# Transfers in phases of four units: SyncE's order of stores and loads in a block-attention kernel

## What was changed

SyncE's loop is cut into four phases of four units. In a phase it first stores four units, each half as it is kept, and then loads the four units that take their slots, each half once its slot's store has landed. Loads of units 8 to 11 follow the store of unit 3, loads of units 12 to 15 that of unit 7; the last two phases have only stores. Nothing else differs.

```diff
+    PHASE = 4
...
-            for u in range(UNITS):
-                for h in range(HALVES):
-                    sp.wait_ge(out_kept, kept_before(u, h + 1))
-                    store(u, h)
-                ahead = u + SLOTS - 1
-                for h in range(HALVES):
-                    if SLOTS <= ahead < UNITS:
-
-                        sp.wait_ge(out_stored[ahead % SLOTS][h], times(ahead - SLOTS))
-                        load(ahead, h)
+            for first_unit in range(0, UNITS, PHASE):
+                phase = range(first_unit, first_unit + PHASE)
+                for u in phase:
+                    for h in range(HALVES):
+                        sp.wait_ge(out_kept, kept_before(u, h + 1))
+                        store(u, h)
+                for u in phase:
+                    if u + SLOTS < UNITS:
+                        for h in range(HALVES):
+
+                            sp.wait_ge(out_stored[u % SLOTS][h], times(u))
+                            load(u + SLOTS, h)
```

## The program it belongs to

```python
y = jnp.einsum('oc,bchw->bohw', w_ptg, x) + b_ptg[None, :, None, None]      # 64 -> 48 channels
y = jnp.pad(y, ...)                                                        # 504 -> 512
y = pixel_unshuffle(y, 8)                                                  # one token = 8x8 pixels
...                                                                        # blocks of 4x4 tokens
sa = jax.nn.softmax(jnp.einsum('bik,bjk->bij', qn, qt), axis=2)            # 16 x 16 in each block
o = jnp.einsum('bij,bjc->bic', sa, g)
...                                                                        # back to pixels
out = jnp.einsum('oc,bchw->bohw', w_out, o) + b_out[None, :, None, None]    # 16 -> 64 channels
return out + x
```

## Where the time went without the edit

| what | before |
|---|---|
| median of three runs | 215.45 us |
| profiled execution, its own time | 216.14 us |
| its span, slowest core (all cores) | 214.6 us (206.8 to 214.6) |
| TensorE busy | 179.6 us (84%), mean granted clock 0.944 |
| VectorE / ScalarE busy | 138.6 / 79.4 us |
| DMA: moved, mean rate | 66.61 MB, 310 GB/s |
| a load of 1,024 KB, issue to landing (median) | 20.7 us |
| a store of 1,024 KB, issue to landing (median) | 23.4 us |
| DMA share of the chain that ended last | 58% |
| end of VectorE's last residual add | 203.88 us |

### One profiled run, no edit

How to read it: one execution, slowest core, us unless ns; L and a number is a source line. 1 busy time by engine, 2 the same in 40 slices (tenths; PEclk the granted TensorE clock), 3 DMA queues, 4 the chain that set the end, 5 groups by cost and what they waited for, 6 DMA issues and landing times.

```text
span 214.6 us, 5316 instructions; the slowest of 8 cores (206.8 to 214.6 us)
## 1 busy us (share of the span) xinstructions
PE 179.6 (84%) x2085; PEld 57.9 (27%) x2087; DVE 138.6 (65%) x240; ACT 79.4 (37%) x158; POOL 0.9 (0%) x9
## 2 busy tenths in 40 slices
PE   6498979999999999999969999999947999776200
PEld 1123232323232323232313232323302323332000
DVE  0004428798888888888837786968790588776900
ACT  2054525344444435353522434344412555310000
POOL 1000000000000000000000000000000000000000
PEclk9999999999999999999997999999985999999755
DMA  5999999999999999999999999999999999999970
GB/s 156 238 307 320 322 333 336 344 328 331 412 289 210 306 320 280 285 335 334 270 346 298 297 311 339 323 296 356 337 315 318 408 348 345 345 350 325 372 304 27
DMA packets 9527, 66.61 MB, mean 310 GB/s; under 512 B 1184, under 2 KB 1312, under 8 KB 5408
## 3 DMA queue, kind: packets, MB, share of 16 engines
q1 hardware_dynamic: 9504, 66.28, 94.5%
HBM read 33.25 MB, written 33.03 MB: 309 GB/s over the span
## 4 chain that ended last, share of the span: by engine, by line
DMA 58%; PE 19%; DVE 10%; issue 3%; SPq 2%; ACT 1%; DVEq 1%; ACTq 0%
DMA out<-X 45%; PE PS L336 13%; DMA X<-x 10%; DVE X L292 8%; DMA par<-params 3%; PE PS L383 2%; PE PS L348 2%; PE PS L367 1%; DVE OF L280 1%; DVE GT L275 1%; SPq L159 1%; SPq L156 1%; ACT QKG L208 1%; PE PS L354 0%; DVEq L43 0%
## 5 line engine op out<-in xcount | busy, mean ns | idle before, releaser
L336 PE MATMUL PS<-X,par 128*32 128x512 f32 (+1 forms) x768 | 98.6, 619 | 8.0 <-DMA X<-x 4.0
L292 DVE SCALAR_TENSOR_TENSOR X<-PS,par,X 128x512 f32<-128x512 f32 (+1 forms) x128 | 85.3, 729 | 0.8 <-PE PS L383 0.8
L213 ACT ACTIVATE QKG<-PS,par 128x512 f32<-128x512 f32 (+1 forms) x84 | 57.1, 681 | 72.7 <-PE PS L336 72.6
L383 PE MATMUL PS<-OF,par 32*128 32x512 f32 (+1 forms) x256 | 37.3, 647 | 5.4 <-DVE X L292 4.5
L275 DVE STREAM_TRANSPOSE GT<-QKG 128x1024 f32<-128x1024 f32 x16 | 19.9, 1245 | 30.4 <-ACT QKG L213 28.5
L336 PEld LDWEIGHTS PS<-X,par 128*32 128x32 f32 x768 | 19.6, 112 | 62.9 <-issue 61.4
L280 DVE STREAM_TRANSPOSE OF<-PS 128x1024 f32<-128x1024 f32 x16 | 20.0, 1248 | 7.3 <-PE PS L367 7.3
L367 PE MATMUL PS<-GT,PT 32*32 32x256 f32 x512 | 21.8, 387 | 2.1 <-issue 1.8
L348 PE MATMUL PS<-QKG 128*64 128x64 f32 x512 | 19.4, 229 | 2.9 <-issue 1.4
L348 PEld LDWEIGHTS PS<-QKG 128*64 128x64 f32 x512 | 17.0, 141 | 17.2 <-issue 17.2
L383 PEld LDWEIGHTS PS<-OF,par 32*128 32x128 f32 x256 | 10.8, 186 | 14.6 <-issue 14.3
(11 more groups left out here) (13 smaller groups left out, 14.1 us busy)
## 6 DMA issues: line engine op xcount, KB each, us to landing
X<-x SPq DMA_DIRECT2D x16, 1024.0 KB, 20.7
out<-X SPq DMA_DIRECT2D x16, 1024.0 KB, 23.4
X<-x SPq DMA_DIRECT2D x16, 992.0 KB, 22.8
out<-X SPq DMA_DIRECT2D x16, 992.0 KB, 23.4
par<-params SPq DMA_DIRECT2D x1, 160.0 KB, 10.6
par<-params SPq DMA_DIRECT2D x1, 51.5 KB, 6.6
```

Source lines behind the costliest of these rows:

```text
L213: nc.scalar.activation(kept, made.rearrange("p (c t) -> p c t", c=PARTCOLS), ACT.Identity, bias=bias[:, kind:kind + 1]).then_inc(qkg_kept, 1)
L292: nc.vector.scalar_tensor_tensor(out=place, in0=made, scalar=bias[:, OUT_BIAS:OUT_BIAS + 1], in1=place, op0=ALU.add, op1=ALU.add).then_inc ...
L336: mm = nc.tensor.matmul(PS[quarter(r), proj_bank(u, j), 0:row_size(u)], W[:, kind, :], slot_rows(u, h, r, 1), start=True, stop=True)
L383: mm = nc.tensor.matmul(PS[:, out_bank(u, h) + q, 0:ROWS * PARTCOLS * size], WO[quarter(q), :], OF[quarter(q), g, :, PARTCOLS * h:PARTCOLS ...
```

## Forecast, written ahead of the run

The prediction took the transfers to bound the kernel, with the engines close behind. A higher rate would save 8 us in the mixed slices, of which 5 us was counted: 215.4 - 5 = 210.4 us, range 204.5 to 217.5.

## Measured

The edit saved 1.2% of the run time.

| | before | after |
|---|---|---|
| median time | 215.26 us | 212.56 us (212.15 to 213.43, 4 runs) |
| ratio, with 95% interval | | 0.9884 [0.9843, 0.9925] |
| profiled execution: spans of the 8 cores | 206.8 to 214.6 us, mean 210.2 | 207.9 to 211.9 us, mean 209.7 |
| TensorE's wait for a load, longest of the 8 cores | 4.0 us | 11.3 us (5.2 or more on every core) |
| end of the last residual add, slowest core | 203.88 us | 207.61 us |

The kernel is 2.7 us faster by the medians and 2.5 us by the ratio; in the profiled executions the mean core gained 0.5 us only. Times are medians of all executions, while the ratios leave out those in which the cores of one half of the chip ran slower together, so where the two differ the ratio is what compares.

The account below looks back on a forecast made before the run.

Parts of the forecast that it names:

- over 2% faster: Whole kernel: the outcome given the highest chance, 0.52, against 0.35 for within 2% and 0.13 for slower by over 2%.
- The transfers bound the kernel: Whole span before the change: the queue is busy for 94.5% of it, with the engines close behind.
- its rate fell only in the last of 40 slices: Queue before the change: its transfer rate was said to fall only in the last slice of the profile.
- Most of the 6.4 us of stalls go: TensorE at unit 14: turned at 180.90 us, not 174.5; with unit 14 landing near 153 us, most of 6.4 us goes.
- early pace: TensorE turning P of units 0 and 1 at 21.91 and 32.81 us, 10.9 us per unit.
- unit 12 would land at 137 us, wanted at 136: Second burst of loads, asked for at about 117 us: unit 12's first half lands about 137 us, wanted at 136.
- Transfers in one direction run at about 335 GB/s in place of 306: Mixed slices 12 to 28, 91 us at 306 GB/s: at 335 they would take 8 us less.
- The sum, 5 us: Whole kernel: half to two thirds of the 8 us counted, as cores are not in step; 215.4 - 5 = 210.4 us.
- The other side, 220 us by a stall and a falling clock: Unit 12's loads land late, TensorE stalls several us, its clock falls, mixture's rate doesn't improve: 220 us; slower by over 2%, 0.13.

## Looking back

### Why the prediction was right, and which of its steps were not

I forecast 210.4 us and 212.56 was measured, inside the range, but what I held likeliest, over 2% faster (0.52), didn't come: it was 1.2%. That the number came so near is in part luck, as the rate it was worked out from did not rise in the mean of the cores (point 3).

The main cause of the measured outcome: before, the queue of transfers sets the end, and the phases make the same 66 MB pass sooner and more evenly over the cores. With every other engine left out, the transfers took 211.25 us one and one, a unit stored and a unit loaded in turn as before (the full kernel before took 213.28 us on that chip), and 206.44 us in phases of four: 4.8 us less, of which 3.0 us on the mean core (206.7 to 203.7), and the rest because the slowest came nearer to the mean (3.2 us above it, then 1.2). Of these 4.8 us the full kernel kept about 2.5 us in the first comparison and about 1.5 us (0.7%) in a second one, on the chip of these two runs, where the mean core gained 0.3 us (208.6 to 208.3) and the slowest 1.3 (211.3 to 209.9). The rest is held back by two bounds that lie together: TensorE's wait for the late load of unit 12, and, with that taken away, the queue, which beside working engines ends later than alone. What in the order makes the transfers pass sooner is not shown; of the 4.2 us between the slowest cores' spans, about half, by an estimate from the rates up to 200 us, lay in the last microseconds, where the mean share of the 16 DMA engines falls from full to nothing (9 us one and one, 5 us in phases).

1. *The transfers bound the kernel: held for the kernel before, not wholly for the one after.* There, on the slowest core, the queue ran dry at 200 to 202 us (DMA share 0.00) and the engines set the end: the last add ended at 207.6 us and the span at 211.9. Before, the queue wasn't full to the last either: its share was 0.69 from 198 to 200 us, while SyncE waited for results, but 10.7 us of transfers followed the last add, and after the change 4.3. I also said that its rate fell only in the last of 40 slices; it fell to 210 GB/s in slice 13 and to 270 in slice 20, at a full share.
2. *Most of the 6.4 us of stalls go: missed.* The 6.4 us were the delay of TensorE against its early pace; its wait for a load was 4.0 us of them, and behind it the granted clock was 0.71 from 162 to 170 us. I forecast that unit 12 would land at 137 us, wanted at 136. On the slowest core it was asked for at 114.4, wanted at about 131.5 (TensorE waited 10.3 us) and landed at 141.8 us, 27.4 us after its issue; every core waited 5.2 to 11.3 us. The stall moved and grew. What it costs: nothing that taking it away brought back. With TensorE fed from another slot and the transfers untouched, the engines ended at 196.3 us, and the kernel still took 0.998 [0.994, 1.001] of the kernel before, beside 0.993 [0.989, 0.997] with the wait, measured on another chip. The queue was then full to 200 us and took 10 us more to end, some DMA engines long before others.
3. *Transfers in one direction run at about 335 GB/s in place of 306: the step that failed.* 306 was the rate of the slowest core alone; in the same stretch, 59 to 150 us, the mean of eight was 316 before and 316 after, while the slowest core's went from 305 to 316. And loads in a phase didn't run at the 331 of the start of the kernel but at about 300, with a slice near 200 at each turn from stores to loads; the stores ran at 335 to 406. From 60 to 180 us the mean of eight went from 323 to 325 GB/s, a gain of about 0.5%, not 9%. With transfers alone it went from 326 to 331, 1.3%.
4. *The sum, 5 us: mis-sized; it measured 2.5 to 2.7.* It took the whole gain from a rate and gave nothing to the cores' becoming alike or to the end of the queue. Before, the cores ran at 280 to 334 GB/s from 60 to 90 us, after at 301 to 310. With transfers alone, one and one, four cores ran at 270 to 277 there and four at 324 to 328; in phases all ran at 301 to 311.
5. *A neighbour's share.* In that run one and one, cores 0 and 1, 2 and 3, 4 and 5, 6 and 7 were each one slow and one fast, and their sums, 597 to 602 GB/s, hardly differ from the 605 to 618 in phases. In the full kernel before, each of these pairs also had one slow and one fast core (sums 593 to 619). That suggests a supply shared by two cores; it was not tested by leaving a core out. The Trainium skill, HBM Reference, section Specifications (TRN2), has the two cores of a pair share one memory's bandwidth, with about 358 GB/s for each when both stream. The last stores of the transfers alone in phases ran mostly at 345 to 366, near that figure, with slices of 368 to 402 at the start of a store phase; the load phases, at about 300, stay under it.
6. *SyncE's waits for fresh stores, 89.1 us before and 31.5 after, were no part of the gain that could be shown.* With each load issued one unit later they fell to 19.9 us, and the kernel took 217.41 us, 2.2% more than before. TensorE now waited 8 to 13 us for loads, but most of the loss was the queue's own: with transfers alone the same edit took them from 211.25 to 214.47 us. There 60.1 us of such waits went with 214.47 us, and 98.6 us with 210.25 us in phases of two.
7. *The other side, 220 us by a stall and a falling clock:* both came (the granted clock was 0.60 from 135 to 150 us on the slowest core), but the queue kept working at a share of 1.00, so they didn't lengthen its work.

Cutting the second phase, so that unit 12 is asked for earlier, needs a third turn to loads. It took TensorE's wait away (2.0 us or less), but the kernel took 212.39 us, beside 211.22 for the plain phases on the same chip.

Open: phases of four end about 5 us later beside working engines than alone (211.2 against 206.4 us), and one and one only 2 us later. Which engine's traffic costs this, or whether the pacing by results does, wasn't tried. A long thin end by itself needs no engine: one and one with transfers alone had one of 9 us. Nor does the number of turns alone explain the order: with transfers alone, four turns in place of eight saved 1.0 us, two in place of four another 3.8. The longest wait of SyncE for a store was 20.9, 20.4 and 7.2 us in these three, and was not changed by itself.

### What to carry to other kernels

Where a queue and the engines end together, taking a stall of 10 us out of one can move nothing, as here: ask of each what it would reach without the other, before counting a gain. Take the rate of all the cores, not of the slowest, before calling a mixture of reads and writes slow. Look at how the DMA engines end, too, as a mean rate doesn't show it. And keep something on the queue behind a store that the issuing engine waits for: one wait of 19 us with nothing behind it brought the DMA engines' share down to 0.64 for 5 us.

### What the runs showed of the hardware

- In phases of four, a turn from stores to loads shows as a slice of 5 us at 177 to 237 GB/s at a full DMA share, while a turn from loads to stores shows as one of about 400 (390 to 428).
- Loads in a phase between stores ran at about 300 GB/s, the first loads of the same kernel at 330 to 337.
- From 60 to 90 us, with all queues full and no other engine running, cores ran at rates from 270 to 328 GB/s in one order of transfers and at 301 to 311 in another.
- The 16 DMA engines of a core don't end together: with the queue full to 200 us, their mean share fell through 0.88, 0.58 and 0.18 to nothing over 10 us beside a kernel's engines, and within 5 us in the same order of transfers alone. One load and one store in turn, alone, took 9 us for it (0.84, 0.55, 0.32, 0.10).
